# Head attention: VectorE's work of the group is placed straight behind the masked outputs of a slot, ahead of its first maximum

## The chip, the core and the metric

The kernel runs on one core of a Trainium2 chip. The metric is the time of one execution on the device in microseconds (us); the median of three runs is given. One more execution was recorded by the hardware profiler, and all rows of the trace are of that one.

## What is computed

A batch of 128 sequences of 128 tokens goes through three layers, with a stream `h` of 64 values a token. The first builds a graph over equal tokens and positional embeddings, the second is a causal attention with ReLU. The change lies in the third, a feed-forward block with attention inside each of 4 heads (`n`), 4 experts (`e`), head size `d` = 16:

```python
sx = einsum('bsh,ndh->bnsd', x, hl_w) + hl_b;  pad = sx == 0
q = einsum('bnsd,neod->bneso', sx, wq); k, v = ...        # per head; x is the layer-normed stream
scores = einsum('bnesd,bntd->bnest', q, k) * d**0.5 + causal
qkv = where(pad, 0, softmax(scores) @ v)                  # (b, n, e, s, d)
gs = softmax(einsum('bnsf,nef->bnse', out, gate_w) + gate_b)   # out: qkv of all experts side by side
mixed = einsum('bnsed,bnse->bnsd', out, gs)
hn = layernorm(mixed + resid, ln_g, ln_b)                 # over d
```

Two small layers, a second layer norm and a softmax over the heads follow. Everything is float32.

## The kernel before, in words

Each layer is a block of its own with one instruction stream per engine; semaphores order the streams. Within an engine the instructions run in the order in which the code issues them, and that order is written out by hand.

`head_attention` works on groups of `GB` = 4 sequences, `NG` = 32 groups. `periods` unrolls a step per group `g`; a step has four slots, one for each sequence `b` of the group. `q` is `g % 4`, `front` is 2 as long as two later groups exist, then 1, then 0. A step overlaps three groups: the attention of `g`, the maxima of the scores of `g + 1`, and keys, values and queries of `g + 2`; the gates of `g - 1` and the norm of `g - 2` run beside it.

TensorE, in each slot: outputs of the sequence before (`L1034`, from the exponentials `c_p` and the values, into the one bank `OB`), scores (`L1022` and the mask, `L1026`, into four banks), natural (`L1041`: turns the masked outputs `c_om` back to rows by tokens, into the one bank `ZB`), maxima task 0 (`L1010`, and `L1011` for the mask), then the slot's part for `g + 2` (b=0: transposes of the normed stream, `L971`; b=1: keys `L978` and, after maxima task 1, values `L986`; b=2 and b=3: half of the queries each, `L996`), maxima task 1 and maxima task 2. A transpose of the maxima (`L1017`) stands in b=0 and b=2. The maxima tasks use two banks in turn: task j + 2 waits until VectorE has reduced task j. Natural waits for `om` (VectorE's `outputs`) and for `oz` of the sequence before. Outputs wait for both exponentials of the sequence.

ScalarE, in each slot: two exponentials from the banks of the scores into `c_p` (`L920`), then evictions for `g + 2` (`turned` L894, `keys` L898, `query` L906), copies of the maxima (`maxima_out` L914), the exponential of the gates (`gates` L925, in b=1) and, ahead of the exponentials of b=3, the roots of `g - 2` (L929, L932), which give `rstd`.

VectorE has in each slot the reduce of task 2 of the slot before, `outputs` (`L783`: multiplies the bank `OB` by the mask `live` into `c_om`), the reduce of task 0 (`maxima(..., b, 0)`, L774, 128x512: "first maximum" below), `scale` of the sequence before (L792, L795, reads `ZB`), and then group work and the reduce of task 1. The group work is: b=0 `norm` of g + 3 (L485, four instructions); b=1 `values` of g + 2 (L758) and `gate_logits` of g - 1 (L800, L805, L807); b=2 `gate_weights` of g - 1 (L812, L814, L816) and `variance` of g - 2 (L823); b=3 `alive` of g + 1 (L766) and `normed` of g - 2 (L828). 

GpSimd does `mixing` of the group before, once a step (L714 to L728), after `gate_weights`. SyncE issues the copies of the keys and of the transposed maxima.

Of the kernel before, what the change touches and what calls it, by code (L numbers as in the profile page):

```python
# [71 lines left out]
def at_least(eng, semaphore, value):  # L72

    if isinstance(value, int) and value <= 0:
        return
    eng.wait_ge(semaphore, value)
# [545 lines left out]
def head_attention(nc, ins, M, banks, ps, out, W, ln, ffn_weights):  # L622
# [5 lines left out]
    with ctx:  # L628
# [43 lines left out]
        with nc.Block() as block:  # L672
# [65 lines left out]
            def _(dve):  # L738
                def norm(g, u):
                    at_least(dve, S["ps_xt"], g - 1)  # L740
                    ln.apply(dve, xn[:, u], H_all, g).then_inc(S["xn"], 1)

                def values(f, q):
                    dve.wait_ge(S["ps_v"], f + 1)
                    if f == 0:
                        dve.wait_ge(S["zeroed"], 3)
                        for r in range(2):
                            dve.tensor_tensor(res[:].rearrange("p (k r d) -> p r k d", k=2, r=2)[:, r],
                                              ps[2 + r][:, 256:256 + H].rearrange("p (k r d) -> p r k d", k=2, r=2)[:, r],
                                              b_res[:].rearrange("p (k r d) -> p r k d", k=2, r=2)[:, r], ALU.add).then_inc(S["res0"], 1)  # L750
                        dve.wait_ge(S["res0"], 2)
                        dve.tensor_reduce(res_sum[:], res[:].rearrange("p (n d) -> p n d", n=NH), X, ALU.add).then_inc(S["res1"], 1)
                        dve.wait_ge(S["res1"], 1)
                        dve.scalar_tensor_tensor(res[:].rearrange("p (n d) -> p n d", n=NH),
                                                 res_sum[:].rearrange("p (n o) -> p n o", o=1).to_broadcast([T, NH, D]), -1.0 / D,
                                                 res[:].rearrange("p (n d) -> p n d", n=NH), ALU.mult, ALU.add).then_inc(S["res"], 1)
                    for r in range(2):
                        i = dve.tensor_tensor(V[:, q, :, :, 0:D].rearrange("p (k r) n d -> p r k n d", r=2)[:, r],  # L758
                                              ps[2 + r][:, 0:2 * H].rearrange("p (k n d) -> p k n d", k=2, n=NH),
                                              b_v[:].rearrange("p (o n d) -> p o n d", o=1, n=NH).to_broadcast([T, 2, NH, D]), ALU.add)  # L760
                    i.then_inc(S["v"], 1)
# [7 lines left out]
                def maxima(f, u, b, j):  # L769
                    at = 0  # L770
                    dve.wait_ge(S["ps_mx"], 3 * (GB * f + b) + j + 1)
                    for a in MAX_TASKS[j]:
                        w = BLK * (a + 1)
                        i = dve.tensor_reduce(nmax[:, u, b // 2, :, b % 2, a], MB[(3 * b + j) % 2][:, at:at + NH * w]  # L774
                                              .rearrange("p (n w) -> p n w", n=NH), X, ALU.max, negate=True)
                        at += NH * w
                    i.then_inc(S["mx"], 1)

                def outputs(g, q, b):
                    dve.wait_ge(S["ps_o"], GB * g + b + 1)  # L780
                    at_least(dve, S["ps_z"], GB * g + b - 1)
                    dve.wait_ge(S["live"], g + 1)
                    dve.tensor_tensor(om[:, b % 2].rearrange("p e (a s) -> p a e s", a=NBLK), OB.rearrange("p (a e s) -> p a e s", a=NBLK, e=NE),  # L783
                                      live[:, q % 2, b].rearrange("p (a o s) -> p a o s", a=NBLK, o=1).to_broadcast([128, NBLK, NE, BLK]),
                                      ALU.mult).then_inc(S["om"], 1)

                def scale(g, u, b):
                    z = ZB[:, 0:NE * Z_COLS].rearrange("p (e c) -> p e c", e=NE)
                    dve.wait_ge(S["ps_z"], GB * g + b + 1)
                    if b == 0:  # L790
                        at_least(dve, S["mix"], g - 1)
                    dve.reciprocal(rs[:, u, b], z[:, :, W_Z:Z_COLS]).then_inc(S["rs"], 1)  # L792
                    dve.wait_ge(S["rs"], GB * g + b + 1)
                    r = rs[:, u, b].rearrange("p e (n o) -> p e n o", o=1)
                    dve.tensor_tensor(oz[:, u, b], z[:, :, 0:W_Z].rearrange("p e (n c) -> p e n c", n=NH),  # L795
                                      r.to_broadcast([T, NE, NH, D + NE]), ALU.mult).then_inc(S["oz"], 1)

                def gate_logits(g, u):
                    dve.wait_ge(S["oz"], GB * (g + 1))
                    dve.tensor_reduce(lg[:, u].rearrange("p b (n k) -> p b n k", n=NH),  # L800
                                      oz[:, u, :, :, :, D:D + NE].rearrange("p b e n k -> p b n k e"), X, ALU.add).then_inc(S["lg0"], 1)
                    dve.wait_ge(S["lg0"], g + 1)
                    v = lg[:, u].rearrange("p b (n e) -> p (b n) e", n=NH)
                    m = lm[:, u].rearrange("p b (n o) -> p (b n) o", o=1)
                    dve.tensor_reduce(lm[:, u].rearrange("p b n -> p (b n)"), v, X, ALU.max).then_inc(S["lm"], 1)  # L805
                    dve.wait_ge(S["lm"], g + 1)
                    dve.tensor_tensor(v, v, m.to_broadcast([T, GB * NH, NE]), ALU.subtract).then_inc(S["lg2"], 1)  # L807
# [12 lines left out]
                def variance(g, u):  # L820
                    dve.wait_ge(S["sq"], g + 1)
                    at_least(dve, S["logs"], g - 1)
                    dve.tensor_reduce(var[:, u], sq[:, u].rearrange("p (c d) -> p c d", d=D), X, ALU.add).then_inc(S["var"], 1)  # L823

                def normed(g, u):
                    dve.wait_ge(S["rstd"], g + 1)
                    z = mix[:, GB * g:GB * (g + 1), :].rearrange("p b (n d) -> p (b n) d", n=NH)
                    dve.tensor_tensor(z, z, rstd[:, u].rearrange("p (c o) -> p c o", o=1).to_broadcast([T, GB * NH, D]), ALU.mult).then_inc(S["y"], 1)  # L828

                def step(g, q, front):  # L830
                    u, v = q % 2, 1 - q % 2
                    first = isinstance(g, int) and g == 0
                    second = isinstance(g, int) and g == 1
                    for b in range(GB):
                        if b == 0:
                            maxima(g, u, 3, 2)
                        elif front:
                            maxima(g + 1, v, b - 1, 2)
                        if b > 0:
                            outputs(g, q, b - 1)  # L840
                        elif not first:
                            outputs(g - 1, (q - 1) % 4, 3)
                        if front:
                            maxima(g + 1, v, b, 0)
                        if b > 0:
                            scale(g, u, b - 1)
                        elif not first:
                            scale(g - 1, v, 3)
                        if b == 0 and front == 2 and g + 3 < NG:
                            norm(g + 3, v)  # L850
                        if b == 1 and front == 2:
                            values(g + 2, (q + 2) % 4)
                        if b == 1 and not first:
                            gate_logits(g - 1, v)
                        if b == 2 and not first:
                            gate_weights(g - 1, v)
                        if b == 2 and g >= 2:
                            variance(g - 2, u)
                        if b == 3 and front:
                            alive(g + 1, (q + 1) % 4)  # L860
                        if b == 3 and g >= 2:
                            normed(g - 2, u)
                        if front:
                            maxima(g + 1, v, b, 1)

# [6 lines left out]
                for b in range(GB):  # L872
                    for j in range(3):
                        if (b, j) != (GB - 1, 2):
                            maxima(0, 0, b, j)
                periods(dve, step)
                outputs(NG - 1, (NG - 1) % 4, 3)
                scale(NG - 1, (NG - 1) % 2, 3)
# [555 lines left out]
```

## Time and profile before

| what | value |
|---|---|
| median of three runs | 1132.93 us (1129.70 to 1133.19) |
| the profiled execution: its own time | 1132.29 us |
| its span, first to last instruction | 1130.4 us |
| TensorE matmuls busy | 996.2 us, 88% |
| VectorE busy | 820.6 us, 73% |
| ScalarE busy | 528.9 us, 47% |
| GpSimd busy | 266.0 us, 24% |

Times of the trace count from the start of the span. Step g=0 begins at about 288 us, step g=1 at about 310, and the last step, g=31, ends near 1008; the final stage follows. A row of the timeline gives the start and the duration of one instruction, or of several alike that follow each other (`x4`), and in square brackets how long the engine had stood idle before it and what released it. PE is TensorE, DVE is VectorE, ACT is ScalarE, POOL is GpSimd. Durations of neighbours on one engine overlap by up to 0.1 us, so what an instruction costs its engine is best taken from start to start.

### The profile page before, as it was taken

What the parts mean: (1) busy time and instruction counts of PE and PEld (TensorE: products, weight loads), DVE (VectorE), ACT (ScalarE), POOL (GpSimd) and SP (SyncE); (2) the same over time, 40 slices, a digit from 0 to 9 for tenths busy, and PEclk for the clock granted to TensorE, in tenths of its full rate; (3) what the DMA queues carried; (4) which work ended last, traced back from release to release, by engine and by line L of the source; (5) the groups of instructions that cost most, each with busy time, mean ns of one, the idle gap of its engine ahead of it and who ended that gap; (6) DMA issues with size and microseconds to landing.
All of it is one profiled execution on the core that took longest, in us unless ns stands there. A gap on an engine that the chain in (4) does not pass through costs nothing.

```text
span 1130.4 us, 25338 instructions
## 1 busy us (share of the span) xinstructions
PE 996.2 (88%) x8958; PEld 638.8 (57%) x8958; DVE 820.6 (73%) x2654; ACT 528.9 (47%) x946; POOL 266.0 (24%) x340
## 2 busy tenths in 40 slices
PE   5998879986999999999999999999999999867885
PEld 4988869973455555555555555555555555434554
DVE  3899979993667777777777777777777776745775
ACT  0111134442455555555555555555555555435663
POOL 0111110001022232223222322232223322342443
PEclk9966689995899999999999999999999999989997
DMA  4433200000000000000000000000000000000112
GB/s 108 102 106 98 79 2 2 1 1 19 12 12 19 15 13 12 17 17 13 12 13 21 12 12 12 22 12 12 12 22 12 12 12 22 3 1 10 47 42 53
DMA packets 52583, 29.02 MB, mean 26 GB/s; under 512 B 41682, under 2 KB 44130, under 8 KB 52466
## 3 DMA queue, kind: packets, MB, share of 16 engines
q1 hardware_dynamic: 39922, 20.76, 7.3%
q10 hardware_dynamic: 12544, 6.71, 2.2%
q8 instruction: 73, 1.20, 0.4%
q14 instruction: 44, 0.36, 0.1%
HBM read 13.80 MB, written 4.19 MB: 16 GB/s over the span
## 4 chain that ended last, share of the span: by engine, by line
PE 40%; DVE 29%; issue 5%; POOL 2%; ACT 1%; SPq 0%; DMA 0%; POOLq 0%; DVEq 0%; ACTq 0%
PE bank L1041 12%; DVE c_nmax L774 12%; PE bank L1010 5%; DVE c_om L783 5%; PE bank L1022 4%; PE bank L996 4%; PE bank L1034 4%; DVE c_xn L485 3%; PE bank L978 2%; PE bank L986 2%; POOL c_qk L1206 2%; PE bank L1340 2%; PE bank L1011 2%; DVE c_oz L795 1%; DVE c_lg L800 1%
## 5 line engine op out<-in xcount | busy, mean ns | idle before, releaser
L774 DVE TENSOR_REDUCE c_nmax<-bank 128x4 f32<-128x512 f32 (+3 forms) x512 | 226.8, 485 | 197.6 <-PE bank L1011 197.4
L920 ACT ACTIVATE c_p<-bank 128x1024 f32<-128x1024 f32 x256 | 248.1, 1021 | 204.6 <-PE bank L1026 204.6
L714 POOL TENSOR_TENSOR c_oz<-c_oz,c_gs 128x256 f32<-128x256 f32 x128 | 78.3, 644 | 556.1 <-DVE c_gs L816 556.1
L1041 PE MATMUL bank<-w_sel,c_om 128*128 128x84 f32 x1024 | 143.9, 284 | 44.8 <-DVE c_om L783 44.8
L1041 PEld LDWEIGHTS bank<-w_sel,c_om 128*128 128x128 f32 x1024 | 124.2, 191 | 66.6 <-DVE c_om L783 65.5
L1010 PE MATMUL bank<-c_kbd,c_qk 128*128 128x512 bf16 (+3 forms) x512 | 142.6, 313 | 5.9 <-DVE c_nmax L774 2.0
L1022 PE MATMUL bank<-c_qk 32*128 32x512 f32 x1024 | 146.9, 643 | 0.4 <-DMA c_qk<-c_nmax_t 0.4
L1034 PE MATMUL bank<-c_p,c_v 128*32 128x512 f32 x1024 | 136.4, 604 | 3.0 <-ACT c_p L920 3.0
L906 ACT ACTIVATE c_qk<-bank,w_b_q 128x512 f32<-128x512 f32 x128 | 81.0, 684 | 60.1 <-PE bank L996 60.1
L1022 PEld LDWEIGHTS bank<-c_qk 32*128 32x128 f32 x1024 | 40.2, 183 | 107.2 <-issue 56.0
L1011 PE MATMUL bank<-w_tri,w_onehot 128*128 128x128 bf16 x512 | 97.9, 220 | 0.0
L783 DVE TENSOR_TENSOR c_om<-bank,c_live 128x512 f32<-128x512 f32 x128 | 87.0, 680 | 2.2 <-PE bank L1034 2.1
L1010 PEld LDWEIGHTS bank<-c_kbd,c_qk 128*128 128x128 bf16 x512 | 55.1, 108 | 58.0 <-DVE c_nmax L774 33.9
L1026 PEld LDWEIGHTS bank<-w_onehot,w_low 32*128 32x128 bf16 x2048 | 43.4, 93 | 69.8 <-issue 69.8
L996 PE MATMUL bank<-c_xt,w_q 64*128 64x256 f32 x512 | 76.5, 419 | 2.8 <-ACT c_qk L906 2.7
L303 ACT ACTIVATE a_xt<-bank,a_inv 128x128 f32<-128x128 f32 x64 | 18.6, 368 | 126.0 <-POOL a_inv L202 67.3
L795 DVE TENSOR_TENSOR c_oz<-bank,c_rs 128x320 f32<-128x320 f32 x128 | 62.9, 491 | 4.4
L996 PEld LDWEIGHTS bank<-c_xt,w_q 64*128 64x128 f32 x512 | 46.4, 194 | 23.9 <-ACT c_p L920 16.3
L337 PE MATMUL bank<-a_pe_rows,a_rel 128*128 128x65 f32 x256 | 53.6, 379 | 2.4 <-DVE a_rel L246 2.4
L337 PEld LDWEIGHTS bank<-a_pe_rows,a_rel 128*128 128x128 f32 x256 | 51.8, 299 | 2.4 <-issue 2.4
L1026 PE MATMUL bank<-w_onehot,w_low 32*128 32x128 bf16 x2048 | 51.7, 215 | 0.0
L1011 PEld LDWEIGHTS bank<-w_tri,w_onehot 128*128 128x128 bf16 x512 | 50.7, 99 | 0.8
(176 smaller groups left out, 1555.4 us busy)
## 6 DMA issues: line engine op xcount, KB each, us to landing
c_kbd<-c_qk SPq DMA_DIRECT2D x128, 64.0 KB, 2.0
a_id_rows<-in_x SPq DMA_DIRECT2D x16, 256.0 KB, 3.3
a_id_rows<-in_x ACTq DMA_DIRECT2D x16, 256.0 KB, 3.4
c_qk<-c_nmax_t SPq DMA_DIRECT2D x256, 4.0 KB
out_h<-c_qk SPq DMA_DIRECT2D x16, 256.0 KB, 2.6
a_pe_rows<-in_table SPq DMA_DIRECT2D x64, 32.0 KB, 2.2
a_pe_rows<-in_table ACTq DMA_DIRECT2D x64, 32.0 KB, 2.1
cst<-in_consts SPq DMA_DIRECT2D x1, 642.0 KB, 4.6
```

The lines of the kernel that those rows point to most:

```text
L337: m = pe.matmul(ps[u][:, q * 66:q * 66 + H + 1], rel[:, s, q, :], pe_rows[:, s, q, :], start=True, stop=True)
L774: i = dve.tensor_reduce(nmax[:, u, b // 2, :, b % 2, a], MB[(3 * b + j) % 2][:, at:at + NH * w] .rearrange("p (n w) -> p n w", n=NH), X, A ...
L783: dve.tensor_tensor(om[:, b % 2].rearrange("p e (a s) -> p a e s", a=NBLK), OB.rearrange("p (a e s) -> p a e s", a=NBLK, e=NE), live[:, q ...
L906: i = act.activation(Q[:, q].rearrange("p b (a e s) -> p e b a s", a=NBLK, e=NE)[:, e].rearrange("p (k r) a s -> p k r a s", r=2), pair(0, ...
L920: act.activation(P[:, b % 2, 2 * h:2 * h + 2, :].rearrange("p n c -> p (n c)"), banks[:, 2 * h * 512:(2 * h + 2) * 512], ACT.Exp).then_inc ...
L996: m = pe.matmul(ps[r][:, k * 2 * T:(k + 1) * 2 * T], w_q[rows, 2 * half + k, :], xt[rows, q % 2, :], start=True, stop=True)
L1010: pe.matmul(o, x[:, 1::2], k[:, :, 1::2], start=(at == 0), stop=False, skip_group_check=True)
L1011: m = pe.matmul(o[:, :, a * BLK:w], onehot[:], tri[:], start=False, stop=True, skip_group_check=True)
L1022: pe.matmul(ps[n], K[r, q, b, :], Q[r, q, b, :], start=True, stop=False, skip_group_check=True)
L1026: m = pe.matmul(ps[n][:, a * T:(a + 1) * T], low[r, a, :], onehot[r, :], start=False, stop=True, skip_group_check=True)
L1034: m = pe.matmul(OB[32 * n:32 * n + 32, :], V[:, q, b, n, :], P[:, b % 2, n, :], start=True, stop=True)
L1041: m = pe.matmul(ZB[:, e * Z_COLS:(e + 1) * Z_COLS], om[:, b % 2, e, :], sel[:, e, :], start=True, stop=True)
```

## The change

In VectorE's step four pieces of group work, `norm`, `gate_logits`, `gate_weights` with `variance`, and `alive` with `normed`, now stand between `outputs` and the first maximum; they stood behind `scale`. `values` stays behind `scale`. In b=1 it stood ahead of `gate_logits` and now comes after it. Nothing else is changed, on no other engine, and no semaphore.

```diff
                         elif not first:
                             outputs(g - 1, (q - 1) % 4, 3)
-                        if front:
-                            maxima(g + 1, v, b, 0)
-                        if b > 0:
-                            scale(g, u, b - 1)
-                        elif not first:
-                            scale(g - 1, v, 3)
                         if b == 0 and front == 2 and g + 3 < NG:
                             norm(g + 3, v)
-                        if b == 1 and front == 2:
-                            values(g + 2, (q + 2) % 4)
                         if b == 1 and not first:
                             gate_logits(g - 1, v)
                         if b == 2 and not first:
...
                             alive(g + 1, (q + 1) % 4)
                         if b == 3 and g >= 2:
                             normed(g - 2, u)
+                        if front:
+                            maxima(g + 1, v, b, 0)
+                        if b > 0:
+                            scale(g, u, b - 1)
+                        elif not first:
+                            scale(g - 1, v, 3)
+                        if b == 1 and front == 2:
+                            values(g + 2, (q + 2) % 4)
                         if front:
                             maxima(g + 1, v, b, 1)
```

## Rows read from the trace of the kernel before

**Rows 1.** The chain that ended last, by engine, on the page, as shares of the span.

```profile
PE 40%; DVE 29%; issue 5%; POOL 2%; ACT 1%; SPq 0%; DMA 0%; POOLq 0%; DVEq 0%; ACTq 0%
```

**Rows 2.** Waits from 334 to 948 us: who for whom, us in total, times, longest.

```profile
PE bank L1041 <- DVE c_om L783: 39.4, 80, 0.6
```

**Rows 3.** Timeline of natural on TensorE, one period (start, us, names, [idle before, releaser]).

```profile
504.56 1.12 PE L1041 MATMUL bank<-w_sel,c_om 128*128 128x84 f32 x8 [0.63 <-DVE c_om L783]
...
510.03 1.12 PE L1041 MATMUL bank<-w_sel,c_om 128*128 128x84 f32 x8
...
515.71 1.12 PE L1041 MATMUL bank<-w_sel,c_om 128*128 128x84 f32 x8 [0.31 <-DVE c_om L783]
...
521.07 1.12 PE L1041 MATMUL bank<-w_sel,c_om 128*128 128x84 f32 x8 [0.54 <-DVE c_om L783]
...
527.34 1.12 PE L1041 MATMUL bank<-w_sel,c_om 128*128 128x84 f32 x8 [0.63 <-DVE c_om L783]
```

**Rows 4.** Timeline of VectorE in the slot of b=3.

```profile
511.47 0.69 DVE L774 TENSOR_REDUCE c_nmax<-bank 128x4 f32<-128x512 f32 x1 [1.50 <-PE bank L1011]
...
512.77 0.42 DVE L766 TENSOR_SCALAR c_live<-c_qk 128x512 f32<-128x512 f32 x1
513.10 0.96 DVE L828 TENSOR_TENSOR mix<-mix,c_rstd 128x256 f32<-128x256 f32 x1
513.98 1.08 DVE L774 TENSOR_REDUCE c_nmax<-bank 128x4 f32<-128x384 f32 x3
```

**Rows 5.** Timeline of TensorE in g=0: natural, and scores before one of them.

```profile
294.92 1.12 PE L1041 MATMUL bank<-w_sel,c_om 128*128 128x84 f32 x8
...
299.19 1.14 PE L1022 MATMUL bank<-c_qk 32*128 32x512 f32 x8
...
300.49 1.12 PE L1041 MATMUL bank<-w_sel,c_om 128*128 128x84 f32 x8
...
305.90 1.12 PE L1041 MATMUL bank<-w_sel,c_om 128*128 128x84 f32 x8
...
311.20 1.12 PE L1041 MATMUL bank<-w_sel,c_om 128*128 128x84 f32 x8
```

**Rows 6.** Timeline of TensorE in g=30: natural and scores.

```profile
970.53 1.12 PE L1041 MATMUL bank<-w_sel,c_om 128*128 128x84 f32 x8 [0.30 <-DVE c_om L783]
...
975.28 1.12 PE L1041 MATMUL bank<-w_sel,c_om 128*128 128x84 f32 x8
...
978.74 1.14 PE L1022 MATMUL bank<-c_qk 32*128 32x512 f32 x8
...
989.70 1.14 PE L1022 MATMUL bank<-c_qk 32*128 32x512 f32 x8
```

**Rows 7.** Timeline of VectorE in g=30, a first maximum.

```profile
976.73 0.69 DVE L774 TENSOR_REDUCE c_nmax<-bank 128x4 f32<-128x512 f32 x1 [1.78 <-PE bank L1011]
```

**Rows 8.** Timeline of VectorE: group work of b=1, b=2 and b=0.

```profile
501.82 0.58 DVE L800 TENSOR_REDUCE c_lg<-c_oz 128x64 f32<-128x256 f32 x1
...
502.83 1.08 DVE L774 TENSOR_REDUCE c_nmax<-bank 128x4 f32<-128x384 f32 x3
...
507.30 0.21 DVE L812 TENSOR_REDUCE c_ls<-c_eg 128x16 f32<-128x64 f32 x1
...
508.30 1.08 DVE L774 TENSOR_REDUCE c_nmax<-bank 128x4 f32<-128x384 f32 x3
...
518.45 0.98 DVE L485 TENSOR_SCALAR c_xn<-h_all,c_ln_mean,c_ln_rstd 128x64 f32<-128x64 f32 x4
```

**Rows 9.** Timeline of ScalarE in the slot of b=2.

```profile
508.24 0.25 ACT L914 ACTIVATE c_nmax_t<-bank 32x128 f32<-32x128 f32 x1
```

**Rows 10.** Timeline of GpSimd, one addition.

```profile
512.81 0.96 POOL L725 TENSOR_TENSOR mix<-mix,c_res 128x256 f32<-128x256 f32 x1
```

**Rows 11.** Timeline of VectorE in g=31, normed.

```profile
1006.07 0.48 DVE L828 TENSOR_TENSOR mix<-mix,c_rstd 128x256 f32<-128x256 f32 x1
```

**Rows 12.** Window 175 to 200: busy us, granted clock, DMA share, GB/s.

```profile
175.00:200.00 25.00, 25.00 (x181) 23.56 (x180) 24.72 (x121) 12.91 (x39) 0.00 (x0) 1.00 0.00 1
```

## The prediction

> **What bounds the kernel now.** I began with the chain of waits on the page [rows 1]: 40% of the span TensorE, 29% VectorE, so neither engine bounds alone and the two hand the work back and forth. The list of waits over 27 periods of the steady stretch says where: TensorE stood 39.4 us, in 80 places of 108, before L1041 (natural) for VectorE's c_om (outputs, L783) [rows 2]. VectorE in turn waits straight behind c_om, 1.50 us from its end to the first maximum of a slot, and that is the time that TensorE needs for natural and the two matmuls of the maximum (natural starts at 510.03, the maximum's reduce at 511.47: 1.44 us) [rows 3, 4]. While TensorE does this VectorE has nothing to do, and its group's work lies after that wait, on the way to the next c_om.
>
> Then the timeline of one period, read by the starts of natural [rows 3]: 504.56, 510.03, 515.71, 521.07, 527.34. Slots last 5.47 (that of b=2), 5.68 (b=3), 5.36 (b=0) and 6.27 us (b=1), a period 22.78. Three of the four following starts of natural waited for c_om (0.31, 0.54 and 0.63 us).
>
> **What TensorE would need if c_om were never late** can be read in the same trace. In the first period (g=0) the group has little work (no gate logits, weights, variance or normed), and natural starts at 294.92, 300.49, 305.90 and 311.20 with no wait at all [rows 5]. Its slots are 5.57 (b=1: keys and values), 5.41 (b=2: half of the queries, a transpose) and 5.30 us (b=3). For b=0 I take the slot of g=30 whose natural was not late: natural at 975.28, the next slot's scores at 978.74 [rows 6], 3.46 us; from scores to a natural that waits for nothing takes as long as from 299.19 to 300.49 in g=0, 1.30 us [rows 5]. Together 4.76 us. That slot has no transposes of xn. But the third maxima task can't start before the first maximum is reduced, at 976.73 + 0.69, 2.14 us behind natural [rows 6, 7], and I count the two short transposes as hidden before that point. The sum is 5.57 + 5.41 + 5.30 + 4.76 = 21.04 us a period, against 22.78: 1.74 us less. As a cross-check, the steady slots without the wait at their end are 5.47, 5.68 - 0.31 = 5.37, 5.36 - 0.54 = 4.82 and 6.27 - 0.63 = 5.64 us [rows 3]: each 0.06 to 0.07 above my figure, so the transposes of b=0 are in fact hidden, and a natural that never waited starts that little earlier. 1.48 us of waits and four times 0.065 are again 1.74; 39.4 us in 27 periods are 1.46 each [rows 2].
>
> **The change part by part.** No instruction, wait or transfer is added or removed; SyncE's and GpSimd's queues stay as they are. On VectorE five pieces of group work move from behind scale to straight behind outputs; values stays where it was, since it waits for TensorE.
>
> What each needs there, by start to start: norm in b=0 4 x 0.31 less overlap, 0.98 us in all; gate_logits in b=1 from 501.82 to 502.83, 1.01; gate_weights and variance in b=2 from 507.30 to 508.30, 1.00; alive and normed in b=3 from 512.77 to 513.98, 1.21 [rows 4, 8]. The gap that takes them is 1.50 us now and grows when c_om is no longer late, since TensorE is then still at the scores: it was 1.78 us in front of the maximum at 976.73 in g=30 [rows 7]. All four fit, the largest with 0.3 us left by today's gap and 0.57 by the wider one. So the moved work costs nothing where it goes, its cover being natural and the first maximum on TensorE; without that cover it would be back on the path at the same 1.0 to 1.2 us.
>
> Where it is taken away VectorE reaches c_om sooner. Slot b=3 as example: from the first reduce at 511.47 to natural at 515.71 are 4.24 us, without the 1.21 of group work 3.03; with the 1.44 in front that makes 4.47 us from natural to natural on VectorE's side. TensorE's side is 5.30 and wins by 0.83 us (by less in practice, as c_om also waits for TensorE's outputs). For b=0 the two sides are 5.36 - 0.98 = 4.38 against 4.76; for b=1 6.27 - 1.01 = 5.26 against 5.57; for b=2 VectorE had been level with TensorE at 5.47 and gets 1.00 of slack. So in no slot is c_om late any more, and the saving is not the 4.20 us of work that was moved but the 1.74 us that TensorE had waited. After that TensorE is the bound.
>
> Do the moved instructions themselves wait? VectorE works in order, so a wait of theirs would hold the first maximum (and with it TensorE's third maxima task), scale (and with it natural) and everything after. gate_logits needs oz of four slots, the last written in b=0. gate_weights needs ScalarE's exponential of the gates, which stands in ScalarE's queue ahead of the weights of b=2; so it is done before natural of b=2 can start, and with gate_logits moved it has its input earlier. variance and normed read what GpSimd wrote a period before. normed needs rstd, whose ScalarE work stands behind the queries of b=2. The copy of the maxima ahead of it begins at 508.24 [rows 9], 3.68 us after its natural at 504.56 [rows 3], and lasts 0.25. I estimate the two small steps behind it at 0.3 each, by the same row, so rstd is there at 4.5 us. VectorE's side of b=2 comes to 5.47 - 1.00 = 4.47 us at the earliest, so it reaches normed, 0.33 behind the start of alive, at 4.8 or later. I find no new wait; the smallest margin is 0.3 us. norm waits for a transpose of the step before. scale stays behind the first maximum, where it is now.
>
> **The port between VectorE and GpSimd.** normed took 0.48 us in g=31 and 0.96 in the steady state, where GpSimd's addition L725 began at 512.81, 0.29 us before it, and lasted 0.96 [rows 4, 10, 11]. So the 1.21 us hold some 0.4 us of such a delay already. gate_weights begins 2.74 us behind natural now and would begin 0.4 us ahead of it, so GpSimd's chain starts 3.1 us earlier in the slot, and alive and normed, themselves some 2.5 to 3 us earlier, meet much the same part of it: I keep 1.21. If nothing collided it would be 0.8, if each of the two had to wait for a whole addition of 0.96 it would be 2.66 (0.74 without collisions plus 2 x 0.96), 0.88 more than the gap of 1.78; the 0.83 of slack takes nearly all of that, so both ends cost nothing to 0.05 us a period, 1.4 us in all.
>
> The Trainium skill ("SBUF — State Buffer", section "Who interferes with whom") says that a VectorE instruction with two SBUF inputs, or in a two-port mode, and a GpSimd instruction that reads SBUF exclude each other for a whole instruction, and that whoever comes second stands still. The doubling of normed agrees. By that rule alive, too, could be held, and moved work could be worth less in its new place; the sum with every collision that it allows is the rival below.
>
> **The sum.** Natural of slot b=0 of g=1 starts at 311.20 and that of g=30 at 970.53 [rows 5, 6]: 659.33 us for 29 periods. At 21.04 they take 610.16: 49.2 us saved. In g=30, from natural at 970.53 to the scores of g=31 at 989.70 are 19.17 us [rows 6]; with three slots of 4.76 and the 3.46 from natural to scores 17.74: 1.4 us. In g=31, which has no first maxima and so no gap, I count nothing, and nothing in g=0 and in the stages before and after. 50.6 us of 1132.29, the profiled execution's own time, leaves 1081.7; the median of the runs, 1132.93, lies 0.06% above it, and leaves **1082.3 us**.
>
> **Rivals.**
> *GpSimd's port takes the gap.* If alive and normed were held for three whole additions of 0.96 us, the work of b=3 would take 3.62 us, 1.84 more than its gap; less the slack of 0.83, slot b=3 grows by 1.0 us, 27 us in all: 1109 us. For it speaks the doubling of normed, against it that normed was held by one addition only and alive, at 0.42 us, between two of them, not at all [rows 4]. 0.06.
> *ScalarE becomes the bound.* The scores of b=3 wait for the copy of the maxima that ends 3.93 us after natural of b=2 [rows 3, 9], and TensorE gets to them at 5.41 - 1.30 = 4.11 us: 0.18 us in hand. Would b=2 and b=3 lose 0.3 us each to ScalarE, 29 x 0.6 = 17 us come back: 1099 us. The first period ran with the same exponentials and queries and shows no such loss. 0.06.
> *Nothing happens.* If TensorE already set every slot, the time would stay at 1133. Slot b=2 is like that (5.47 against 5.41), the other three are not. 0.03.
> *Slower: TensorE's clock falls.* TensorE will have almost no idle time left. At the lower of its two levels (1.2 of 2.4 GHz) a period that TensorE bounds would take twice as long, 21 us more, so 50.6/21 = 2.4 of the 29 periods there would use up the gain; with five the time is 1082 + 105 = 1187 us. Against it: in 175 to 200 us TensorE was busy 25.00 of 25 us at a granted clock of 1.00, the upper level [rows 12]. 0.03.
> *The forecast*: 0.82, by itself 1076 to 1090.
>
> **How the numbers follow.** The likeliest case gives 1082. Its own range comes from 0.15 us a period either way in the four slot times (4.4 us) and 0.2% between runs (2.2 us). The stated range, 1076 to 1094, adds the nearer half of the ScalarE rival on the upper side. A change of under 0.3% (3.4 us) can't be told from none. Faster: 0.82 + 0.06 + 0.06 = 0.94; same 0.03; slower 0.03.
>
> **What would show it.** In the changed profile natural (L1041, at a shifted line or the same) waits for c_om next to never between 311 and 930 us (39.4 us before); a period is 21.0 us and its slots 4.8, 5.6, 5.4 and 5.3; VectorE's wait before the first maximum shrinks from 1.5 to some 0.4 to 0.8 us although the gap grew; the chain of waits moves nearly all to TensorE; TensorE is over 98% busy in the steady windows at clock 1.00. Wrong would be: a slot b=3 above 5.5 with normed at over 1 us (GpSimd), a wait of scores or outputs for ScalarE, or a first reduce that begins more than 1.44 us behind natural in b=0, where TensorE waits for it.

## The result, and the profile after

| | before | changed |
|---|---|---|
| median | 1132.65 us (4 runs, 1129.70 to 1133.19) | 1085.14 us (4 runs, 1083.69 to 1085.83) |
| profiled execution, its own time | 1132.29 us | 1085.19 us |
| its span | 1130.4 us | 1083.3 us |

The kernel before has a fourth run here, which takes its median from 1132.93 to 1132.65 us. The ratio is 0.9584, 95% interval 0.9565 to 0.9603: 47.5 us faster. The forecast was 1082, with a range of 1076 to 1094.

The chain of waits by engine, on the page of the changed kernel, answers to [rows 1]:

```profile
PE 66%; DVE 5%; POOL 2%; issue 2%; ACT 1%; SPq 0%; DMA 0%; POOLq 0%; ACTq 0%
```

VectorE's share of it went from 29% to 5%. TensorE's natural over one period, from the timeline, answers to [rows 3]:

```profile
501.34 1.12 PE L1041 MATMUL bank<-w_sel,c_om 128*128 128x84 f32 x8
...
506.10 1.12 PE L1041 MATMUL bank<-w_sel,c_om 128*128 128x84 f32 x8
...
511.66 1.12 PE L1041 MATMUL bank<-w_sel,c_om 128*128 128x84 f32 x8
...
517.07 1.12 PE L1041 MATMUL bank<-w_sel,c_om 128*128 128x84 f32 x8
...
522.38 1.12 PE L1041 MATMUL bank<-w_sel,c_om 128*128 128x84 f32 x8
```

No row has a wait in brackets any more. The slots are 4.76 (b=0), 5.56, 5.41 and 5.31 us, 21.04 a period where it was 22.78. In the list of waits natural's wait for c_om, 39.4 us in [rows 2], is missing altogether; what is left of VectorE waiting on TensorE, beside 7.9 us of values for its own matmuls, is this (waits from 334 to 900 us; us, times, longest):

```profile
DVE c_nmax L774 <- PE bank L1011: 89.1, 108, 1.0
...
DVE c_om L783 <- PE bank L1034: 5.8, 27, 0.2
```

VectorE in the slot of b=3, with GpSimd's addition beside it, from the timeline of the changed kernel; it answers to [rows 4, 10]:

```profile
515.91 0.69 DVE L783 TENSOR_TENSOR c_om<-bank,c_live 128x512 f32<-128x512 f32 x1 [0.21 <-PE bank L1034]
...
516.52 0.42 DVE L766 TENSOR_SCALAR c_live<-c_qk 128x512 f32<-128x512 f32 x1
...
516.73 0.79 POOL L725 TENSOR_TENSOR mix<-mix,c_res 128x256 f32<-128x256 f32 x1
...
516.86 0.95 DVE L828 TENSOR_TENSOR mix<-mix,c_rstd 128x256 f32<-128x256 f32 x1
...
518.51 0.69 DVE L774 TENSOR_REDUCE c_nmax<-bank 128x4 f32<-128x512 f32 x1 [0.70 <-PE bank L1011]
```

c_om is ready 0.47 us ahead of natural (516.60 against 517.07), the group work follows at once, and the first maximum still finds VectorE idle, for 0.70 us. normed meets the addition here too and takes 0.95 us; it costs nothing, since it lies in the gap.

Where the 47.1 us of span come from, by the starts of natural, of the scores of g=31 and of the final stage:

| stretch | before | changed | saved |
|---|---|---|---|
| start to natural of slot b=0, g=1 | 311.20 | 312.04 | -0.84 |
| 29 periods, to natural of slot b=0, g=30 | 659.33 | 609.97 | 49.36 |
| to the scores of g=31 | 19.17 | 17.73 | 1.44 |
| to the first matmul of the final stage | 23.91 | 24.06 | -0.15 |
| final stage, to the end of the span | 116.8 | 119.5 | -2.7 |

### The profile page after: what moved, and what is told of

Read it like the earlier page. It is cut to its first block, busy times and chain, and to the rows that moved or that the text cites. A ratio compares the mean times of both kernels' runs of the same rounds, so it can differ in the third digit from the quotient of the medians.

```text
span 1083.3 us, 25338 instructions
## 1 busy us (share of the span) xinstructions
PE 992.3 (92%) x8958; PEld 642.3 (59%) x8958; DVE 831.4 (77%) x2654; ACT 519.9 (48%) x946; POOL 261.0 (24%) x340
## 4 chain that ended last, share of the span: by engine, by line
PE 66%; DVE 5%; POOL 2%; issue 2%; ACT 1%; SPq 0%; DMA 0%; POOLq 0%; ACTq 0%
PE bank L1022 13%; PE bank L1041 12%; PE bank L1034 12%; PE bank L1010 8%; PE bank L996 7%; PE bank L1026 3%; DVE c_nmax L774 2%; PE bank L1011 2%; PE bank L978 2%; PE bank L1340 2%; PE bank L986 2%; POOL c_qk L1206 2%; PE bank L1333 1%; PE bank L1354 1%; DVE c_qk L1226 1%
```

## The experiments

Each kernel was timed in three rounds beside the kernel before on the same chip; the kernel before had medians of 1132.5 to 1134.9 us in these comparisons, so ratios are the surer figure.

**One part alone, four kernels.** Each is the kernel before with one slot's group work put ahead of the first maximum. For b=0:

```diff
                         elif not first:
                             outputs(g - 1, (q - 1) % 4, 3)
+                        if b == 0 and front == 2 and g + 3 < NG:
+                            norm(g + 3, v)
                         if front:
                             maxima(g + 1, v, b, 0)
...
-                        if b == 0 and front == 2 and g + 3 < NG:
-                            norm(g + 3, v)
```

> Only norm (b=0) is moved ahead of the first maximum. Theory (TensorE's wait for c_om is what is saved): slot b=0 goes from 5.36 to 4.76 us, 28 periods, 17 us less than before, 1115.7; the other slots stay. Rival (VectorE's moved work is saved in full): 28 x 0.98 = 27 us, 1105. Rival (only all parts together help): 1132.6.

> Only gate_logits (b=1) is moved. Theory: slot b=1 goes from 6.27 to 5.57 us in 29 periods and a little in g=30, 20.8 us less, 1111.9. Rival (moved work saved in full): 30 x 1.01 = 30 us, 1102.

> Only gate_weights and variance (b=2) are moved. Theory: TensorE already bounds this slot, so 1.0 us of VectorE work taken off gives only the 0.06 us by which natural starts earlier, 29 times: 1.9 us less, 1130.8, not to be told from no change. Rival (moved work saved in full): 29 us, 1104.

> Only alive and normed (b=3) are moved. Theory: slot b=3 from 5.68 to 5.30 us, 10.9 us less, 1121.8. Rival (moved work saved in full): 28 x 1.21 = 34 us, 1099. Rival (GpSimd's additions hold normed and the first maximum comes late): no gain, 1132.

| moved | median | ratio (95%) | slots b=1, 2, 3, 0 in the trace |
|---|---|---|---|
| nothing (before) | 1134.1 | | 6.27, 5.47, 5.68, 5.36 |
| norm, b=0 | 1116.85 | 0.9844 (0.9827 to 0.9861) | 6.27, 5.47, 5.68, 4.75 |
| gate_logits, b=1 | 1113.62 | 0.9807 (0.9777 to 0.9837) | 5.57, 5.47, 5.67, 5.36 |
| gate_weights and variance, b=2 | 1123.36 | 0.9889 (0.9858 to 0.9920) | 6.27, 5.41, 5.30, 5.36 |
| alive and normed, b=3 | 1123.88 | 0.9906 (0.9881 to 0.9931) | 6.27, 5.47, 5.30, 5.36 |

b=0, b=1 and b=3 came out as the first theory had it, 17.3, 20.5 and 10.2 us less, each in its own slot alone, down to the slot time read from g=0 and g=30. That the moved work is saved in full is out: norm is 0.98 us long and saved 0.6.

b=2 missed: 10.7 us less where 1.9 were expected. Its own slot did what was said, 5.41 us. The rest is in the slot of b=3, in which nothing was moved. The timeline of this kernel shows why:

```profile
533.26 0.73 POOL L725 TENSOR_TENSOR mix<-mix,c_res 128x256 f32<-128x256 f32 x1
534.07 0.61 POOL L728 TENSOR_TENSOR c_sq<-mix 128x256 f32<-128x256 f32 x1
...
536.03 0.42 DVE L766 TENSOR_SCALAR c_live<-c_qk 128x512 f32<-128x512 f32 x1
536.37 0.42 DVE L828 TENSOR_TENSOR mix<-mix,c_rstd 128x256 f32<-128x256 f32 x1
```

GpSimd's chain starts as soon as gate_weights is done, so with that moved it is over (534.68) before normed begins, and normed takes 0.42 us instead of the 0.96 of [rows 4]. The other three single moves have it at 0.96 (b=0 and b=1) and 0.87 (b=3). In that last one it is not the addition that it meets: normed has moved ahead of it, to the end of GpSimd's four multiplications.

```profile
506.44 2.67 POOL L714 TENSOR_TENSOR c_oz<-c_oz,c_gs 128x256 f32<-128x256 f32 x4 [16.00 <-DVE c_gs L816]
...
508.53 0.87 DVE L828 TENSOR_TENSOR mix<-mix,c_rstd 128x256 f32<-128x256 f32 x1
```

**Which half of b=2 does it.** Two kernels that move gate_weights alone and variance alone.

```diff
+                        if b == 2 and not first:
+                            gate_weights(g - 1, v)
                         if front:
                             maxima(g + 1, v, b, 0)
...
-                        if b == 2 and not first:
-                            gate_weights(g - 1, v)
```

> Only gate_weights (b=2) is moved, variance stays. Theory now (moving it starts GpSimd's chain earlier, and its addition L725 is over before normed of b=3, which stays late, so normed takes 0.42 us instead of 0.96): slot b=3 falls from 5.68 to 5.30 us without any work of its own being moved, about 11 us less, 1121. Rival (b=2 had slack to give after all): slot b=2 shorter than 5.41 and b=3 unchanged.

> Only variance (b=2) is moved, gate_weights stays, so GpSimd starts when it did. Theory: normed stays at 0.96 us, slot b=3 at 5.6 to 5.7, slot b=2 goes to 5.41: 2 us less, 1131. Rival (any VectorE work taken from b=2 is what shortened b=3): b=3 shorter by up to 0.3 us, 1124.

With gate_weights alone 1122.03 us, 0.9890 (0.9870 to 0.9910); slots 6.27, 5.41, 5.30, 5.36; all 26 normed between 334 and 930 us take 0.42 us. With variance alone 1131.53 us, 0.9977 (0.9961 to 0.9994); slots 6.26, 5.41, 5.68, 5.36, normed 0.95 to 0.96. In that kernel's timeline the collision is there again:

```profile
536.12 0.42 DVE L766 TENSOR_SCALAR c_live<-c_qk 128x512 f32<-128x512 f32 x1
536.23 0.90 POOL L725 TENSOR_TENSOR mix<-mix,c_res 128x256 f32<-128x256 f32 x1
536.45 0.96 DVE L828 TENSOR_TENSOR mix<-mix,c_rstd 128x256 f32<-128x256 f32 x1
```

So taking 0.33 us of VectorE work out of b=2 gives what was expected of it, and starting GpSimd earlier gives 0.38 us in another slot. The Trainium skill ("SBUF — State Buffer", section "Who interferes with whom") has a VectorE instruction with two SBUF inputs and a GpSimd one that reads SBUF exclude each other, the second to come standing still; normed at 0.42 us with GpSimd at rest and at 0.87 to 0.96 with a GpSimd instruction running agrees, and so does the addition, 0.90 us here behind alive and 0.73 in the kernel above with nothing beside it.

**How much room is left, and where.** One more VectorE instruction per slot in the changed kernel, a reduce of 128x512 constants whose result is not used; first in the gap, then behind scale.

```diff
                             normed(g - 2, u)
+                        if front:
+                            dve.tensor_reduce(extra[:, b:b + 1], cst[:, 0:512], X, ALU.add)
                         if front:
                             maxima(g + 1, v, b, 0)
```

> The changed kernel with one more VectorE instruction in each slot with a first maximum, a reduce of 128x512 constants (about 0.6 us start to start), between the group work and the first maximum. The result is not used. Theory (the gap in front of the first maximum has 0.7 to 1.0 us left): nothing, 1085 within 3 us, though VectorE works some 75 us more. Rival (VectorE's queue is still on the path): 0.6 x 120 = 72 us more, 1157.

> The changed kernel with the same extra reduce behind scale instead, ahead of the second maxima task. Theory: c_om has only 0.35 to 0.47 us in hand there, so 0.6 us more makes it late by some 0.3 us in b=0 and b=1 and hardly in b=2 and b=3: 0.6 us a period, 1085 + 17 = 1102 (12 to 25 more). Rival (place does not matter): the same as with the reduce in the gap.

In the gap: 1084.16 us, 0.9563 (0.9537 to 0.9589), the same as without it, and the slots are 5.56, 5.41, 5.30 and 4.76. Behind scale: 1100.41 us, 0.9719 (0.9703 to 0.9735), slots 5.84, 5.42, 5.30 and 5.06; 16 us more than the same instruction in the gap costs. Natural waits for c_om again there, in two slots of a period, 11.6 us between 334 and 900 us:

```profile
505.48 1.12 PE L1044 MATMUL bank<-w_sel,c_om 128*128 128x84 f32 x8 [0.23 <-DVE c_om L784]
...
511.32 1.12 PE L1044 MATMUL bank<-w_sel,c_om 128*128 128x84 f32 x8 [0.21 <-DVE c_om L784]
```

VectorE in the slots of b=1 and b=3 of the kernel with the gap filled, from its timeline:

```profile
506.45 0.68 DVE L857 TENSOR_REDUCE c_extra<-cst 128x1 f32<-128x512 f32 x1
507.30 0.69 DVE L775 TENSOR_REDUCE c_nmax<-bank 128x4 f32<-128x512 f32 x1 [0.18 <-PE bank L1014]
...
349.23 0.67 DVE L857 TENSOR_REDUCE c_extra<-cst 128x1 f32<-128x512 f32 x1
350.01 0.69 DVE L775 TENSOR_REDUCE c_nmax<-bank 128x4 f32<-128x512 f32 x1
```

It takes 0.67 us; in b=1 0.18 us of the gap are still free, in b=3, the tightest, the first maximum follows it without a wait of its own. One instruction, one length, two places: nothing or 16 us. That is the change itself in small, and it shows that the place counts and not VectorE's sum of work.

**The same gap closed from TensorE's side.** Natural and the first maxima task exchanged on TensorE, in the changed kernel and in the kernel before.

```diff
                         scores(g, q, b)
+                        if front:
+                            maxima(g + 1, (q + 1) % 4, b, 0)
                         if before:
                             natural(*((g, b - 1) if b else (g - 1, 3)))
-                        if front:
-                            maxima(g + 1, (q + 1) % 4, b, 0)
```

> The changed kernel with TensorE's natural and first maxima task exchanged, so that the first maximum can be reduced 1.05 us earlier. Theory: the 0.28 us that TensorE waits for that reduce in b=0 (and in the slots of g=30) go, 29 x 0.28 + 0.9 = 9 us less, 1076. Rival (ScalarE's exponentials then bound b=0): under 3 us gained.

> The kernel before with TensorE's natural and first maxima task exchanged and VectorE's order untouched. VectorE then has its first maximum ready straight behind c_om and waits for natural only at scale. Theory (what counts is VectorE's wait between c_om and the next c_om, whichever way it is shortened): slots 4.5, 6.0, 5.4 and 5.3 us, 21.2 a period, 1088. Rival (only the moved group work helps): 1132.

In the kernel before: 1084.27 us, 0.9569 (0.9551 to 0.9587), slots 5.97, 5.43, 5.26 and 4.45, a period of 21.11. With VectorE's order untouched its wait for the first maximum falls from 1.50 us to between nothing and 0.96; a new one for natural, ahead of scale, is 0.22 to 0.61, and the one ahead of values in b=1 grows from 0.30 to 0.90. Natural's wait for c_om is left in one slot alone, that of b=2 (6.5 us between 334 and 900 us, where it was 36.4):

```profile
507.36 1.11 PE L1041 MATMUL bank<-w_sel,c_om 128*128 128x84 f32 x8
...
513.33 1.12 PE L1041 MATMUL bank<-w_sel,c_om 128*128 128x84 f32 x8 [0.24 <-DVE c_om L783]
...
518.76 1.07 PE L1041 MATMUL bank<-w_sel,c_om 128*128 128x84 f32 x8
```

So what counts is VectorE's wait between one c_om and the next, whichever way it is shortened. That the time comes out the same as the change's is chance: b=0 is 0.31 us shorter than there, and b=1 0.40 us longer (5.97 against 5.57), as gate_logits then still stands between values and c_om.

In the changed kernel: 1071.96 us, 0.9464 (0.9439 to 0.9489), more than was expected. It is the fastest kernel of the study. Natural over one period:

```profile
500.52 1.07 PE L1041 MATMUL bank<-w_sel,c_om 128*128 128x84 f32 x8
...
504.97 1.07 PE L1041 MATMUL bank<-w_sel,c_om 128*128 128x84 f32 x8
...
510.50 1.07 PE L1041 MATMUL bank<-w_sel,c_om 128*128 128x84 f32 x8
...
515.88 1.07 PE L1041 MATMUL bank<-w_sel,c_om 128*128 128x84 f32 x8
```

Slot b=0 is 4.45 us, 0.31 shorter, as TensorE's wait for the reduce of the first maximum is gone: from the start of the last matmul ahead of its third maxima task to the start of the next are 0.06 us now, where they were 0.33. The other three are 0.03 to 0.04 us shorter as well, and natural's group of matmuls takes 1.07 us instead of 1.12; 20.62 a period, 29 x 0.42 = 12 us. Why natural is shorter here was not looked into; that it follows a maxima task is not enough, as the 1.11 us at 507.36 in the kernel above do so too.

**What stands outside the periods.** The changed kernel once more, and one with idle TensorE time filled near the end.

```diff
+        def warm(pe, n):
+            for _ in range(n):
+                pe.matmul(MB[0], onehot[:], low[:].rearrange("p a t -> p (a t)"), start=True, stop=True)
...
                 outputs(NG - 1, (NG - 1) % 4, 3)
+                warm(pe, 3)
                 natural(NG - 1, 3)
+                warm(pe, 14)
...
```

and three, six and eight such matmuls behind the first `turn1`, `first` and `second` of the final stage, and three ahead of each outputs of g=31 behind its slot b=0.

> The changed kernel once more. Theory (the 3 us that the prediction was off come from the stages around the periods, where TensorE's clock comes back at another moment in each execution, and not from the change): the periods are again 21.04 us, while the first natural, 295.75 us then, and the final stage, 119.5 us then, move by more than 1 us. Rival (the change lengthens the final stage): 119.5 again.

> The changed kernel with short matmuls of no use (128x512, their result is not read) on TensorE wherever it waits in g=31 and in the first steps of the final stage. Theory (the final stage begins at the lower level of TensorE's clock because TensorE stands idle ahead of it): the granted clock stays at 1.00, the final stage is 4 to 7 us shorter than 118, 1079. Rival (the extra matmuls delay the real ones by as much): within 2 us of 1085.

The changed kernel had 1082.18 us this time (4 runs, 1080.35 to 1085.71), ratio 0.9549 (0.9526 to 0.9572). Its periods are 21.03 us again; its first natural is at 292.60 instead of 295.75, and the final stage lasts 117.7 us (960.8 to 1078.5) instead of 119.5. Over all profiles of the study, that of the kernel with extra matmuls aside, the final stage lasted 116.8 to 119.6 us and the first natural lay between 289.3 and 299.0; the stages ahead of it are the same code in all of them. So the stages around the periods scatter by some 3 and 10 us by themselves. The final stage shows it in the granted clock; the changed kernel's first execution:

```profile
965.00:975.00 10.00, 6.50 (x10) 2.68 (x11) 1.66 (x2) 2.93 (x4) 5.05 (x6) 0.50 0.00 0
975.00:985.00 10.00, 7.60 (x26) 4.91 (x25) 4.95 (x8) 4.85 (x10) 1.27 (x1) 0.67 0.01 2
985.00:995.00 10.00, 9.12 (x49) 6.22 (x48) 6.11 (x19) 6.72 (x15) 2.54 (x2) 0.95 0.00 1
```

and its second:

```profile
965.00:975.00 10.00, 7.37 (x17) 4.29 (x18) 2.37 (x3) 3.43 (x5) 2.34 (x3) 0.50 0.00 0
975.00:985.00 10.00, 7.37 (x36) 4.26 (x34) 5.67 (x13) 6.25 (x14) 1.27 (x1) 0.96 0.01 2
```

The column behind the five engines is the granted clock, 1.00 being the upper level of 2.4 GHz and 0.50 the lower of 1.2. In narrower windows it came back some 15 us into the stage both times, at about 979 and 976 us. In the first execution it then fell to 0.50 once more, from about 982.5 to 986 us, and in the second it did not; the first one's final stage was 1.8 us longer.

The kernel with the extra matmuls has 1079.83 us (1077.29 to 1083.15), ratio 0.9510 (0.9490 to 0.9531), 2.4 us below the changed kernel on the same chip: less than expected, and the two intervals overlap at 0.953. Its final stage is 116.6 us, as short as the 116.8 of the kernel before. The clock stayed at 1.00 up to 975 us and was 0.83 in the window behind, where no extra matmuls stood. So a gain is possible, and neither it nor its 4 to 7 us are shown.

## Why the prediction was right, and where it was not

**The bound.** TensorE's 39.4 us before natural, and the slots in which "c_om were never late", were the right things to read. The four slot times that were taken from slots without a wait in the same trace, 5.57, 5.41, 5.30 and 4.76, came out to 0.01 us. The 29 periods saved 49.36 us where 49.2 were forecast, g=30 1.44 where 1.4 were.

**The cover.** All four pieces fit into the gap, and the extra reduce shows that two thirds of a microsecond more would, with nothing to spare in b=3. The forecast had VectorE's remaining wait there at 0.4 to 0.8 us; it is 0.70 to 0.81 in b=1 to b=3 and 1.01 in b=0, because there the gap is 1.90 us (c_om ready 0.46 us ahead of natural, the first maximum 1.44 behind it) and norm takes some 0.9 of it. (The forecast's 0.98 is the duration of its row; from the start of norm to that of the next instruction it is 0.89 us.)

**No new waits.** rstd, the exponential of the gates and the sums of GpSimd were all there in time; the only new wait on VectorE is 0.21 us in front of c_om of b=2, for TensorE's outputs, behind which there was slack. ScalarE took nothing back either: slots b=2 and b=3, where that rival had its 0.3 us each, are 5.41 and 5.30.

**The port.** The forecast kept 1.21 us for alive and normed, since GpSimd's chain and both instructions would move together; they did, and normed is 0.95 us. Taken for the whole change that was right. It put the collision at some 0.4 of the 1.21 us, from normed's 0.48 in g=31; it was 0.54. What it didn't see is that this collision alone was behind all of the 0.38 us that slot b=3 lost to VectorE. The experiment on b=2 alone was expected to give 1.9 us on just that account and gave 10.7. The parts are therefore not additive: 17.3, 20.5, 10.7 and 10.2 are 58.7 us, 11 more than all together, mostly as b=2's move and b=3's each remove the same wait in b=3.

**What missed.** The sum counted "nothing in g=0 and in the stages before and after". Those took 3.7 us more in the profiled execution (0.84, 0.15 and 2.7), which is all that lies between 1081.7 and 1085.2. By the scatter between executions of the same code this is no effect of the change: in the second profile of it the final stage was 1.8 and the start 3.2 us shorter. But the likeliest case allowed 2.2 us for what differs between runs, too little. How near the forecast came is in part luck: the start of this layer lay within 0.8 us of the one before where it can move by ten, and the same kernel's median was 1082.18 us in the later comparison. The sum over the periods is what the trace confirms.

**Slower, by the clock.** The rival didn't come: from 311 to 930 us TensorE was busy 614.95 of 619 us (576.41 before) and the granted clock was 1.00 in both.

```profile
311.00:930.00 619.00, 614.95 (x6593) 341.77 (x6589) 485.15 (x1257) 353.90 (x555) 171.54 (x232) 1.00 0.06 16
```

## What to carry to other kernels

Where two engines hand work back and forth, look for the wait that stands straight behind the handed-over result. Here work put into it was free as far as it fitted (nothing for 0.67 us a slot), while the same work behind it cost 16 us. What such a change can give is not the work moved but the other engine's wait, and here the slots in the same trace in which that wait happens to be missing showed it to a hundredth of a microsecond. Ask also what a third engine starts on: moving the piece that GpSimd waits for shifted a collision out of a slot in which nothing was moved. If the engine that waits does so for the other's order of work, exchange it there as well: that was worth 13 us more.

## What was not expected of the hardware

- normed, a VectorE product with both inputs in SBUF, took 0.42 us alone and 0.96 us beside a GpSimd addition. Starting GpSimd some 3 us earlier, by moving 0.67 us of VectorE work in another slot, shortened the slot of b=3 by 0.38 us in each of 28 periods.
- TensorE's clock fell to its lower level while TensorE stood idle ahead of this layer, and stayed there until after 290 us, although TensorE was busy 2.3 to 4.6 of each 5 us from 260 us on. It rose at about 293 us, when TensorE had been at work since a pause between 291 and 292. Windows of the changed kernel:

```profile
250.00:255.00 5.00, 0.00 (x0) 0.00 (x0) 3.97 (x22) 0.55 (x2) 1.20 (x1) 0.71 0.00 0
...
285.00:290.00 5.00, 4.15 (x20) 1.63 (x22) 3.87 (x12) 0.00 (x0) 0.00 (x0) 0.50 0.01 3
290.00:295.00 5.00, 4.54 (x45) 2.06 (x41) 2.19 (x5) 2.34 (x4) 0.00 (x0) 0.69 0.00 1
295.00:300.00 5.00, 5.00 (x60) 2.75 (x52) 2.76 (x9) 2.63 (x3) 0.00 (x0) 1.00 0.07 17
```

The moment of that rise differs between executions of the same code. In the kernel with the reduce behind scale, whose layer starts in the same way, the clock rose at about 272 us, fell again at 279 and rose at 282, and its first natural is the earliest of all, at 289.3; in the kernel with b=2 alone moved it rose between 298 and 299, and its first natural is the latest, at 299.0. Such differences come to some microseconds; the two medians of the changed kernel lie 3 us apart, 0.3%, which is more than the error of the prediction's sum over the periods.
